# The last block's quantised rows: made by VectorE instead of GpSimd, in tiles that nothing else uses any more

## What was changed

Only the last block's rows are touched. They are made by VectorE in two passes a half instead of three GpSimd passes. The passes go through xn[0] and xn[1] into xnfm[0], which has room for all four chunks. The transposes go to the second half of wv_sb, with a semaphore each. Chunks 2 and 3 of x are loaded into the first half of wv_sb. Loads, makes, transposes and biases move to earlier steps. The bias of chunk 3 moves out of the tail.

```diff
-LAST_LOAD = {(0, 1): 0, (0, 2): 1, (5, 0): 2, (6, 3): 3}
-LAST_MAKE = {(4, 4): 0, (5, 3): 1, (6, 4): 2, (7, 2): 3}
-LAST_TURN = {(5, 2): 0, (6, 3): 1, (7, 2): 2, (7, 4): 3}
-LAST_BIAS = {(5, 2): 0, (6, 1): 1, (7, 1): 2}
-END_BIAS = (0, 0)
+LAST_LOAD = {(0, 1): 0, (0, 2): 1, (1, 3): 2, (1, 4): 3}
+LAST_MAKE = {(3, 4): 0, (4, 4): 1, (5, 4): 2, (6, 3): 3}
+LAST_TURN = {(4, 2): 0, (5, 2): 1, (6, 2): 2, (7, 1): 3}
+LAST_BIAS = {(4, 3): 0, (5, 2): 1, (6, 1): 2, (7, 1): 3}
@@ xres_of
-            if t == NT - 1 and tc < 2:
-                return xpre[tc], xpre_free[tc], f"XP{tc}"
-            i = (4 * t + (tc - 2 if t == NT - 1 else tc)) % NXR
+            if t == NT - 1:
+                if tc < 2:
+                    return xpre[tc], xpre_free[tc], f"XP{tc}"
+                return wv_sb[:, 2048 * (tc - 2):2048 * (tc - 1)].bitcast(F32), wv_free[0], f"XS{tc}"
+            i = (4 * t + tc) % NXR
@@ new
+        def xqfm_of(t, tc):
+            if t == NT - 1:
+                return wv_sb[:, 4096 + 1024 * tc:5120 + 1024 * tc], wv_free[1]
+            return xqfm[tc % 2][:, :], xqfm_free[tc % 2]
+
+        def xq_make_last(tc):
+            t = NT - 1
+            buf, g = xres_of(t, tc)[0], t % 3
+            for hf in range(2):
+                cols = slice(512 * hf, 512 * hf + 512)
+                tmp = xn[hf][:, :].bitcast(F32)
+                a = P.op("vector", lambda e, cols=cols, tmp=tmp: e.tensor_scalar(
+                    out=tmp, in0=buf[:, cols], scalar1=negm[g][:, tc:tc + 1],
+                    scalar2=alpha[g][:, tc:tc + 1], op0=ALU.add, op1=ALU.mult),
+                    waits=[xres_ready[(t, tc)], stats[("alpha", t)]] + xn_free[hf] + xnfm_free[NT % 2])
+                v = P.op("vector", lambda e, hf=hf, tmp=tmp: e.tensor_scalar(
+                    out=xnfm[NT % 2][:, 1024 * tc + 512 * hf:1024 * tc + 512 * hf + 512], in0=tmp,
+                    scalar1=MAGIC, scalar2=MAGIC, op0=ALU.add, op1=ALU.subtract), waits=[a])
+            xq_ready[(t, tc)] = v
+            stats[("taken", t, tc)] = a
@@ xq_turn
+            dst, free = xqfm_of(t, tc)
+            dst = dst.rearrange("p (a b) -> p a b", a=8)
+            src = xnfm[NT % 2][:, 1024 * tc:1024 * tc + 1024] if t == NT - 1 else xq[:, :]
+            tok = P.turn(dst, src, f"TL{tc}" if t == NT - 1 else f"TQ{tc % 2}",
+                         [xq_ready[(t, tc)]] + free)
@@ group_f
-            b, tok = group(8, lambda k: xqfm[tc % 2][:, 128 * k:128 * (k + 1)],
+            rows, free = xqfm_of(t, tc)
+            b, tok = group(8, lambda k: rows[:, 128 * k:128 * (k + 1)],
@@ the tail
-                    if t == NT and at == END_BIAS:
-                        xq_bias(t - 1, 3)
```

More of the change, by code:

```diff
@@ L287, in build_nc @@
         dn = [ps(f"dn{i}", 512) for i in range(2)]
-        dma_sems = (["TN", "TQ0", "TQ1", "C", "CK", "CI", "CW", "CB", "XS2", "XS3", "WV0", "WV1", "WO", "WQ", "EA", "EB", "FA", "FB"]
+        dma_sems = (["TN", "TQ0", "TQ1", "TL0", "TL1", "TL2", "TL3", "C", "CK", "CI", "CW", "CB", "XS2", "XS3", "WV0", "WV1", "WO", "WQ", "EA", "EB", "FA", "FB"]
                     + [f"W{i}" for i in range(4)] + [f"WB{i}" for i in range(16)] + [f"WG{i}" for i in range(4)] + [f"WS{i}" for i in range(4)]
@@ L336, in build_nc @@
         wb_free = [[], []]
+        wv_free = [[], []]
         wqk_ready = {}
@@ L604, in xr_load @@
             xres_ready[(t, tc)] = P.dma("sync", buf[:, :], xh[rows_of(t, tc), :], sem, waits=free)
+        def xqfm_of(t, tc):
[17 more added lines that the diff above has]
+            stats[("taken", t, tc)] = a
         def xq_make(t, tc):
+            if t == NT - 1:
+                xq_make_last(tc)
+                return
             buf, g = xres_of(t, tc)[0], t % 3
@@ L632, in xq_turn @@
         def xq_turn(t, tc):
-            dst = xqfm[tc % 2][:, :].rearrange("p (a b) -> p a b", a=8)
-            tok = P.turn(dst, xq[:, :], f"TQ{tc % 2}", [xq_ready[(t, tc)]] + xqfm_free[tc % 2])
-            xq_free[:] = [tok]
+            dst, free = xqfm_of(t, tc)
[3 more added lines that the diff above has]
+                         [xq_ready[(t, tc)]] + free)
+            if t < NT - 1:
+                xq_free[:] = [tok]
             xqfm_ready[(t, tc)] = tok
@@ L695, in group_v @@
             xnfm_free[t % 2] = [tok]
+            wv_free[half][:] = [tok]
             def evac():
@@ L712, in group_f @@
         def group_f(t, tc, half):
-            b, tok = group(8, lambda k: xqfm[tc % 2][:, 128 * k:128 * (k + 1)],
+            rows, free = xqfm_of(t, tc)
+            b, tok = group(8, lambda k: rows[:, 128 * k:128 * (k + 1)],
                            lambda k: wq_sb[:, 1024 * k + 512 * half:1024 * k + 512 * (half + 1)],
                            [xqfm_ready[(t, tc)], late_w["wq"]])
-            xqfm_free[tc % 2] = [tok]
+            if t < NT - 1:
+                free[:] = [tok]
             ui, u = u_of(t, tc, half)
```

## The computation

```python
xn  = layernorm(x)                                   # x: (32, 2048, 1024)
x_s = maximum(amax(abs(xn), -1), 1e-6) / 127         # one scale for each row
x_q = clip(round(xn / x_s), -128, 127)               # the quantised rows
ffn = (x_q @ weight_q.T) * x_s * weight_scale + bias
out = x + attention(xn @ w_in.T) @ w_out.T + ffn     # 16 heads, window 512
```

## Baseline

| | before |
|---|---|
| timed runs | 1630.64, 1654.71, 1867.44 us (median 1654.71) |
| the profiled execution's own time | 1626.06 us |
| its span, slowest core (7) | 1624.4 us |
| spans of the 8 cores | 1612.8 to 1624.4 us |
| granted clock of TensorE, mean of a core | 0.993 to 0.996 |
| busy: TensorE / ScalarE / VectorE / GpSimd | 1576.1 (97%) / 1058.5 (65%) / 937.5 (58%) / 840.8 us (52%) |
| chain that ended last | TensorE 88%, GpSimd 4%, DMA 4% |

### Its profile

How to read it: one execution, slowest core, us unless ns; L and a number is a source line. 1 busy time by engine, 2 the same in 40 slices (tenths; PEclk the granted TensorE clock), 3 DMA queues, 4 the chain that set the end, 5 groups by cost and what they waited for, 6 DMA issues and landing times.

```text
span 1624.4 us, 29492 instructions; the slowest of 8 cores (1612.8 to 1624.4 us)
## 1 busy us (share of the span) xinstructions
PE 1576.1 (97%) x8736; PEld 747.4 (46%) x8736; DVE 937.5 (58%) x1699; ACT 1058.5 (65%) x1966; POOL 840.8 (52%) x1258
## 2 busy tenths in 40 slices
PE   5788999999999999999999999999999999999997
PEld 2334444454444445444444544445444444544443
DVE  3644647556474665646556574655747566565453
ACT  4564776767656676776754667677675666767662
POOL 6325545535564564545546553464536645464275
PEclk9999999999999999999999999999999999999999
DMA  8948643635446353443535445343453634435232
GB/s 157 234 103 201 160 121 104 175 92 137 134 119 177 105 144 111 133 133 105 147 120 152 134 119 148 112 129 120 122 153 109 175 106 132 135 105 164 78 81 82
DMA packets 208705, 213.96 MB, mean 132 GB/s; under 512 B 139932, under 2 KB 140060, under 8 KB 208040
## 3 DMA queue, kind: packets, MB, share of 16 engines
q1 hardware_dynamic: 203368, 197.40, 42.9%
q0 software_dynamic: 5184, 14.68, 5.3%
HBM read 153.31 MB, written 37.75 MB: 118 GB/s over the span
## 4 chain that ended last, share of the span: by engine, by line
PE 88%; POOL 4%; DMA 4%; issue 1%; DVE 1%; ACT 1%; SPq 0%; POOLq 0%; DVEq 0%; ACTq 0%
PE dn L645 63%; PE oa L897 7%; PE ob L897 7%; PE sc L828 5%; PE sc L805 5%; DMA xqfm<-xq 1%; POOL xres L628 1%; DMA wv_sb<-wv 1%; DMA xpre<-x 1%; POOL u L737 1%; POOL xqt L610 1%; DMA xres<-x 1%; POOL xqt L614 1%; POOL xq L617 0%; POOL xpre L628 0%
## 5 line engine op out<-in xcount | busy, mean ns | idle before, releaser
L845 ACT ACTIVATE p<-sc,kbias_sb 128x512 bf16<-128x512 f32 (+3 forms) x1120 | 493.2, 535 | 270.8 <-PE sc L828 203.9
L645 PE MATMUL dn<-xnfm,wqk 128*128 128x512 bf16 x1920 | 447.3, 379 | 0.5 <-DMA xnfm<-xn 0.5
L737 POOL TENSOR_TENSOR u<-u,xres 128x256 f32<-128x256 f32 x240 | 170.6, 731 | 269.7 <-DVE u L754 243.2
L881 DVE TENSOR_TENSOR p<-p,tri_sb 128x512 bf16<-128x512 bf16 (+1 forms) x608 | 254.6, 420 | 91.9 <-ACT p L862 85.3
L645 PEld LDWEIGHTS dn<-xnfm,wqk 128*128 128x128 bf16 x1920 | 179.7, 98 | 218.1 <-issue 19.2
L862 ACT ACTIVATE p<-sc 128x1024 bf16<-128x1024 f32 (+3 forms) x228 | 218.0, 956 | 86.5 <-PE sc L805 85.8
L645 PE MATMUL dn<-wq_sb,xqfm 128*128 128x512 bf16 x1024 | 245.4, 383 | 10.5 <-DMA xqfm<-xq 8.2
L645 PE MATMUL dn<-wv_sb,xnfm 128*128 128x512 bf16 x1024 | 241.9, 379 | 2.4 <-DMA wv_sb<-wv 2.4
L645 PE MATMUL dn<-wout_sb,ofm 128*128 128x512 bf16 x1024 | 241.7, 380 | 0.0
L897 PE MATMUL oa<-p,vst 128*128 128x256 bf16 (+3 forms) x896 | 219.6, 300 | 9.7 <-DVE ofm L923 8.8
L897 PE MATMUL ob<-p,vst 128*128 128x256 bf16 (+3 forms) x896 | 217.6, 299 | 0.0
(11 more groups left out here) (76 smaller groups left out, 1704.8 us busy)
## 6 DMA issues: line engine op xcount, KB each, us to landing
wqk<-w2bf SPq DMA_DIRECT2D x224, 256.0 KB, 2.9
xpre<-x SPq DMA_DIRECT2D x64, 512.0 KB, 4.4
xres<-x SPq DMA_DIRECT2D x64, 512.0 KB, 4.6
out<-u SPq DMA_DIRECT2D x124, 256.0 KB, 2.3
wqk<-w POOLq DMA_DIRECT2D x16, 256.0 KB, 6.9
w2bf<-wqk SPq DMA_DIRECT2D x16, 256.0 KB, 3.2
wq_sb<-w POOLq DMA_DIRECT2D x8, 256.0 KB, 11.2
wv_sb<-wv POOLq DMA_DIRECT2D x2, 1024.0 KB, 17.4
```

Of the source, the lines that this page charges most:

```text
L645: tok = P.op("tensor", lambda e, k=k: e.matmul(out=dn[b][:, :], lhsT=lhs(k), rhs=rhs(k), start=(k == 0), stop=(k == n - 1)), waits=(waits ...
L737: a = P.op("gpsimd", lambda e, q=q: e.tensor_tensor(out=u[:, 256 * q:256 * q + 256], in0=u[:, 256 * q:256 * q + 256], in1=buf[:, 512 * hal ...
L845: tok = P.op("scalar", lambda e, c0=c0, c1=c1, hp=hp, o=o: e.activation(out=pbuf[b % NPB][:, 512 * hp + c0:512 * hp + c1], in_=sc[b % 2][: ...
L881: mask_done[b] = P.op("vector", lambda e: e.tensor_tensor(out=pt, in0=pt, in1=m, op=ALU.mult), waits=[exp_done[b], c_tok])
```

## Expected

TensorE was taken as full to about 1590 us, then GpSimd, with TensorE waiting for transposes. Gains of 5.1 and 1.7 us, less up to 1 us and 1 us, leave about 5 us off 1630.64: 1625 us, range 1613 to 1648 us.

## Measured

Change in run time: -0.36%.

Over ten timings of each kernel the median fell from 1629.58 us to 1622.51 us. Four of the ten before and three of the ten after were slow, with the cores of one die at a lower granted clock whatever the kernel, and the ratio compares the means of the others, 1627.5 and 1621.6 us. It is 0.9964 with a 95% interval of 0.9953 to 0.9976. That is 5.9 us won, far inside 2% and clear of zero.

What follows compares the result with a forecast made beforehand.

Steps and rivals of the forecast that it cites:

- The two waits: Block 15 into the tail: issuing transposes several steps earlier removes TensorE's waits of 2.31 and 2.77 us, 5.1 us.
- The clock: From 1600 to 1610 us: granted clock of 0.83 after the idle stretch should stay at 1.00, worth 1.7 us.
- What comes back: In the tail: first P group may come up to 1 us too early; VectorE's added passes cost 1 us in all.
- VectorE's bursts: Block 15 and tail: 16 added passes, 8 to 11 us in bursts, can delay an eviction or mask; 1 us charged.

## Afterwards

### Why the prediction was right

**The main cause.** The last block's rows were made too late, in tiles still in use, so TensorE waited 2.31 us for chunk 2 and 2.77 us for chunk 3 and then ran at half clock for 3.4 us. Tiles of their own and earlier steps took all of that away; the move to VectorE, which the change is named after, added nothing to them. With only the engine put back to GpSimd the ratio to the kernel before was 0.9963, against 0.9964 for the whole change. With VectorE alone, in the old tiles at the old steps, the last stretch (block 15 and the tail) took 129.3 to 133.1 us against 129.1 to 129.3 us before. In one place the engine does count: with the new tiles but the old steps, VectorE left no wait for a transpose and the last stretch was 124.7 us, with GpSimd 126.7 to 127.1 us. So an earlier step or a faster engine cures the second wait, and the earlier step is the better cure, 123.5 us.

**The two waits, 5.1 us: right.** The prediction read both as waits for transposed rows, though the profile names a mask for the first, and gave one cure for both, an earlier issue of the transposes. The runs show two: with new tiles alone the first was gone and a second of 2.94 us stayed; with the earlier steps as well that was gone too. That the steps would not do without the tiles, the prediction does not say.

**The clock, 1.7 us: right.** The prediction charged the half clock behind the idle stretch as a term beside the wait. Twelve extra matmuls in the second wait, with nothing else changed, gave 1.7 us back on the five of eight cores on which the clock then stayed at 1.00.

**The sum.** Per core 5.08 us of waits and 1.7 us of clock went, and a wait of 1.04 us and 0.1 us in block 15 came: 5.08 + 1.7 - 1.04 - 0.1 = 5.6 us. The last stretch gives 129.15 - 123.52 = 5.6 us for the slowest cores of the two profiles, the timed ratio 5.9 us, and the prediction said "about 5 us".

**What comes back, 2 us: mis-sized, it was 1.1 us.** The prediction took off "up to 1 us" because the first P group needs the last pair's normalised output. The wait is 1.04 us, but not quite for that: the first P group needs the bank of chunk 3's first F group, whose eviction stands in VectorE's queue behind the normalisation (1597.65 to 1598.34), and that waits for ScalarE. So the size was right and the cause close to it. The prediction took off another 1 us for VectorE's bursts. The 16 passes took 9.8 us, inside the 8 to 11 us forecast, but at the steps chosen they cost 0.1 us in all (the last stretch up to ScalarE's first read for head pair 6 of block 15 is 91.35 us, and 91.25 us with GpSimd making the same rows in the same tiles at the same steps). The fear was sound all the same: in the new tiles at the old steps the last stretch was 1.2 us longer, and in the old tiles VectorE's stands gave TensorE some 6 us of new waits. What decides is whether VectorE has to stand, and whether an eviction is due just then.

**The time.** 1625 us was forecast and 1622.51 us measured. The start, 1630.64 us, was the lowest of three runs; the median of ten is 1629.58 us. That is 1.1 us of the 2.5 us. Most of the rest is the gain: about 5 us was forecast, the ratio gives 5.9 us and the two medians lie 7.1 us apart. The range, 1613 to 1648 us, would have held the kernel before as well, so what bears the prediction out is its terms and not the range.

### What to carry to other kernels

Before moving late work to a faster engine, ask whether it is late because the engine is slow, because a tile is still in use, or because its place in the program is late: here free space in tiles that nothing used any more and an earlier place won 5.6 us on either engine, and the engine alone, in the old tiles, won nothing. Take care not to give an engine that evicts TensorE's results an instruction that waits for a DMA to leave a tile: VectorE's stand of 4.06 us for one tile became 2.78 us of TensorE. Count an idle stretch of TensorE near the end with the half clock that may follow it, here 1.7 us on top of 5.1 us.

### What the runs showed of the hardware that was not expected

The clock falls after the first or after the second of two idle stretches (2.3 and 2.8 us in the kernel before, some 6 us apart), and which one differs from core to core of the same program: behind the second on seven cores of the kernel before and behind the first on one, behind the first on three and not at all on five once twelve extra matmuls filled the second, and with the new tiles alone, where one stretch of 2.9 us is left, on six cores and not on two. No run here shows what decides it. Once fallen it stayed at half for 3.4 us though TensorE had work (in the kernel before, three windows of 2 us behind the second wait were granted 0.70, 0.50 and 0.94; the missing clock adds up to 0.60 + 1.00 + 0.12 = 1.7 us, and at half clock that is 3.4 us). Windows of 1 us give the same 1.7 us for every fall, on every core of the four kernels in which the clock fell. Where it fell behind the first wait in the kernel before, the lost time was hidden, since chunk 3 was late anyway (1.2 us of wait instead of 2.8): that core's last stretch was 127.4 us instead of 129.1.

A pass of VectorE from fp32 in the core's memory (SBUF) is longer while GpSimd works. Timeline of the kernel after, core 2: a chunk with GpSimd idle, and one beside its bias additions.

```profile
1540.77 0.54 DVE L621 TENSOR_SCALAR xn<-xpre,small 128x512 f32<-128x512 f32 x1
1541.41 0.43 DVE L625 TENSOR_SCALAR xnfm<-xn 128x512 bf16<-128x512 f32 x1
...
1553.20 3.28 POOL L656 TENSOR_TENSOR xres<-xres,biasb_sb 128x256 f32<-128x256 f32 x4
1553.45 0.89 DVE L621 TENSOR_SCALAR xn<-xpre,small 128x512 f32<-128x512 f32 x1
1554.44 0.70 DVE L625 TENSOR_SCALAR xnfm<-xn 128x512 bf16<-128x512 f32 x1
```

The two passes take 0.54 and 0.43 us alone and 0.89 and 0.70 us beside GpSimd, whose four additions took 3.28 us where they take 2.55 to 2.8 us elsewhere in that trace. The Trainium skill (SBUF — State Buffer, "Who interferes with whom") says that VectorE in a mode that uses two ports, which tensor_scalar can enter, shares a pair of ports with GpSimd, and that the one that comes second is blocked for the other's whole instruction. The slowing on both sides fits that; no run here isolates it.
